# Shared experts of a mixture-of-experts layer: weights held in the array, two token tiles moving

**Trace summary.** One profiled execution on the slowest core, in us unless ns is written; L12 is line 12 of the kernel. 1 busy time (PEld: TensorE's weight loads), 2 busy tenths in 40 slices (PEclk: granted clock), 3 DMA queues, 4 the chain that ended last, 5 costly groups with the idle time before them and its releaser, 6 DMA issues.

```text
span 560.6 us, 11604 instructions
## 1 busy us (share of the span) xinstructions
PE 532.9 (95%) x4468; PEld 390.0 (70%) x4468; DVE 268.3 (48%) x573; ACT 162.4 (29%) x306; POOL 58.8 (10%) x70
## 2 busy tenths in 40 slices
PE   7979999999999989998699999999999999999996
PEld 6667787787888878886477777555555555556774
DVE  3547767767776357888444222122222222222244
ACT  1244434534444315444221111122211221121111
POOL 2000000000000013122102341000000000000450
PEclk9699999999999999999889999999999999999999
DMA  9600000000594076000252115468888778761231
GB/s 302 258 0 20 20 1 19 19 1 18 177 396 196 2 307 261 2 0 1 69 214 76 49 56 212 157 215 289 306 280 284 270 289 311 268 215 63 66 104 66
DMA packets 24457, 82.06 MB, mean 146 GB/s; under 512 B 2881, under 2 KB 16513, under 8 KB 20322
## 3 DMA queue, kind: packets, MB, share of 16 engines
q1 hardware_dynamic: 21536, 75.93, 37.2%
q0 software_dynamic: 1536, 4.20, 2.3%
q10 hardware_dynamic: 1346, 1.38, 0.8%
HBM read 73.11 MB, written 8.39 MB: 145 GB/s over the span
## 4 chain that ended last, share of the span: by engine, by line
PE 86%; DVE 5%; issue 4%; DMA 2%; ACT 1%; POOL 0%; SPq 0%; DVEq 0%; POOLq 0%
PE ps L1626 16%; PE ps L1585 13%; PE ps L1192 11%; PE ps L1653 8%; PE ps L1613 6%; PE ps L1226 5%; PE ps L1245 5%; PE ps L1270 5%; PE ps L1258 3%; PE ps L1463 3%; DMA w_routed<-in_w_qr 2%; PE ps L1241 1%; PE ps L1218 1%; PE ps L1511 1%; DVE w_routed L588 1%
## 5 line engine op out<-in xcount | busy, mean ns | idle before, releaser
L1626 PE MATMUL ps<-w_routed,xnT 128*64 x320 | 93.8, 436 | 0.6 <-issue 0.6
L1585 PE MATMUL ps<-w_shared,xT_all 128*128 128x384 f32 (+1 forms) x256 | 76.6, 444 | 0.0
L1160 ACT COPY hidT<-ps 128x384 f32<-128x384 f32 x36 | 17.2, 479 | 181.0 <-PE ps L1192 176.1
L1626 PEld LDWEIGHTS ps<-w_routed,xnT 128*64 128x64 f32 x320 | 42.0, 137 | 37.4 <-issue 26.1
L1585 PEld LDWEIGHTS ps<-w_shared,xT_all 128*128 128x128 f32 x256 | 48.2, 195 | 18.0 <-issue 2.8
L889 DVE COPY hidT<-ps 128x256 f32<-128x256 f32 x36 | 15.3, 424 | 92.9 <-PE ps L1192 90.2
L1192 PE MATMUL ps<-consts_a,w_routed 128*128 128x128 f32 x400 | 51.7, 275 | 6.2 <-ACT w_routed L1012 2.9
L1192 PEld LDWEIGHTS ps<-consts_a,w_routed 128*128 128x128 f32 x400 | 44.5, 141 | 13.5 <-issue 4.6
L1653 PE MATMUL ps<-w_routed,hidT 128*64 x200 | 47.4, 384 | 0.0
L1626 PE MATMUL ps<-w_shared,xnT 128*64 128x384 f32 (+1 forms) x160 | 46.9, 436 | 0.0
L1626 PE MATMUL ps<-x_up,xnT 128*64 128x384 f32 (+1 forms) x160 | 46.9, 436 | 0.0
(11 more groups left out here) (175 smaller groups left out, 879.4 us busy)
## 6 DMA issues: line engine op xcount, KB each, us to landing
w_routed<-in_w_routed SPq DMA_DIRECT2D x8, 1920.0 KB, 14.1
x_up<-in_w_routed SPq DMA_DIRECT2D x10, 1280.0 KB, 5.7
w_shared<-in_w_routed SPq DMA_DIRECT2D x10, 1280.0 KB, 6.0
b_down<-in_w_routed SPq DMA_DIRECT2D x10, 640.0 KB, 5.5
w_shared<-in_w_routed SPq DMA_DIRECT2D x10, 640.0 KB, 4.9
w_shared<-in_w_shared SPq DMA_DIRECT2D x1, 3840.0 KB, 12.1
w_shared<-in_w_uvo SPq DMA_DIRECT2D x1, 2560.0 KB, 15.5
x_slots<-sil SPq DMA_DIRECT2D x16, 160.0 KB, 2.2
```

What stands on the lines that cost most here:

```text
L1160: act.copy(hidT[:, 0:3, :], ps[:, 4, 0:CA].rearrange("p (c t) -> p c t", t=P)).then_inc(hT_a, 1)
L1585: last = pe.matmul(ps[:, b, 0:hi - lo], xT_all[:, i, k, :], w[:, at:at + hi - lo], start=k == 0, stop=k == KT - 1)
L1626: last = pe.matmul(ps[rows, b, 0:hi - lo], xnT[:, k, rows], w, start=k == 0, stop=k == KT - 1)
```

**Old kernel.**

| what | value |
|---|---|
| median of three runs | 560.95 us (557.5 to 562.01) |
| profiled execution, its own time | 562.37 us |
| span of the profiled execution | 560.6 us |
| TensorE matmul busy | 532.9 us, 95% |
| TensorE weight loads busy | 390.0 us, 70% |
| VectorE busy | 268.3 us, 48% |
| ScalarE busy | 162.4 us, 29% |
| TensorE's share of the chain that ended last | 86% |
| mean granted TensorE clock | 0.982 |

**Reference program.**

```python
# xt: 1024 x 256 (layernormed); sg, su: 2 x 640 x 256; sd: 2 x 256 x 640
sgate = silu(einsum('th,jih->tji', xt, sg))
sup = einsum('th,jih->tji', xt, su)
out = out + einsum('tji,jhi->th', sgate * sup, sd)   # out: the routed experts' sum
return x + out
```

**Modification.** A shared block becomes a pair of tiles with one expert, cut into five pieces of 128 inner values. The expert's gate, up and down weights are loaded in the array, 128 by 128; the transposed tokens of two tiles move, 256 columns. The product comes out with inner values on its partitions, so it is the weight of the down product as it stands: the shared experts' transposes and their copies are gone. The down product of piece m-2 follows the up products of piece m. Five pairs come ahead of the routed units and three behind them. Three buffers and three PSUM banks take the pieces in turn. Two tiles are added to `x_sb` at once, and the last pair's two tiles apart. The counts on which scatters, gathers and weight loads wait are put in terms of pieces.

```diff
+PAIRS = [(j, i) for j in range(NSH) for i in range(0, NT, 2)]
+GF = NT // 2 + 1
+MF = GF * IC
+MN = len(PAIRS) * IC
 ...
+            def shared_up(m):
+                j, i = PAIRS[m // IC]
+                after(pe, up_hid, m - 2)
+                for half_, c in enumerate((0, I)):
+                    for k in range(KT):
+                        at = k * 2 * I + c + m % IC * P
+                        last = pe.matmul(ps[:, UP_BANK[m], half_ * D:(half_ + 1) * D].rearrange("p (n t) -> p n t", n=2),
+                                         w_shared[:, j, at:at + P], xT_all[:, i:i + 2, k, :], start=k == 0, stop=k == KT - 1)
+                last.then_inc(up_ps, 1)
+
+            def shared_down(m):
+                g, c = m // IC, m % IC
+                apart = Y_BANK[g][0] != Y_BANK[g][1]
+                pe.wait_ge(up_hid, m + 1)
+                if c == 0:
+                    after(pe, added, g - 1)
+                for n in range(2):
+                    last = pe.matmul(ps[:, Y_BANK[g][n], n * D:(n + 1) * D], hidT_ring[m % 3][:, n * P:(n + 1) * P],
+                                     w_shared[:, PAIRS[g][0], GU + c * D:GU + (c + 1) * D], ...)
 ...
+            def gated(m):                       # ScalarE
+                act.wait_ge(up_ps, m + 1)
+                after(act, up_hid, m - 1)
+                act.activation(sil_ring[m % 2], ps[:, UP_BANK[m], 0:D], ACT.Silu).then_inc(up_sil, 1)
 ...
+            def product(m):                     # VectorE
+                dve.wait_ge(up_sil, m + 1)
+                dve.tensor_tensor(hidT_ring[m % 3], sil_ring[m % 2], ps[:, UP_BANK[m], D:2 * D], ALU.mult).then_inc(up_hid, 1)
 ...
-            for n in range(1, NF):
-                shared_a(n, n)
-                hidden_T(n - 1)
-                shared_b(n, n)
-                if n == NF - 1:
-                    slots_T(0)
-                shared_down(n - 1, n - 1)
+            for m in range(3, MF):
+                shared_up(m)
+                shared_down(m - 2)
+            slots_T(0)
+            shared_down(MF - 2)
+            shared_down(MF - 1)
 ...
             ahead = pair_a(0, now, True)
-            hidden_T(NF - 1)
+            slots_T(1)
             pair_b(0, now)
-            slots_T(1)
-            shared_down(NF - 1, NF - 1)
+            pe.wait_ge(added, GF)
 ...
-            for t in range(1, NL):
-                n = NF + NU + t
-                shared_a(n, NF + t)
-                hidden_T(n - 1)
-                shared_b(n, NF + t)
-                shared_down(n - 1, NF + t - 1)
-            hidden_T(n)
-            shared_down(n, NF + NL - 1)
+            for m in range(MF + 2, MN):
+                shared_up(m)
+                shared_down(m - 2)
+            shared_down(MN - 2)
+            shared_down(MN - 1)
```

More of the change, by code:

```diff
@@ L46 @@
 ZC = 16
-SHARED = [(j, i) for j in range(NSH) for i in range(NT)]
-NF = NT + 2
-NL = len(SHARED) - NF
+PAIRS = [(j, i) for j in range(NSH) for i in range(0, NT, 2)]
+GF = NT // 2 + 1
+MF = GF * IC
+MN = len(PAIRS) * IC
+UP_BANK = [(0, 1, 2)[m % 3] for m in range(MF)] + [(7, 0, 2)[m % 3] for m in range(MN - MF)]
+Y_BANK = [(5, 5), (4, 4), (5, 5), (4, 4), (5, 5), (1, 1), (3, 3), (4, 5)]
 WARM_UP = 12
@@ L253, in build @@
         y_sb = sb("y_sb", [P, D])
+        hidT_ring = [hid[:, 0:2 * P], hid[:, 2 * P:4 * P], hidT_store[:, 0:2 * P]]
+        sil_ring = [sil[:, 0:2 * P], sil[:, 2 * P:4 * P]]
         got = [xn3, w_shared[:, 0, 0:NT * D].rearrange("p (n d) -> p n d", d=D)]
@@ L258, in build @@
             picked_done rank_ps slots_done scattered uxT_ps uxT ga_ps gb_ps sil_a sil_b hid_a hid_b
-            hT_ps hT_a hT_b y_ps y_done y_out out_ready""".split()
+            hT_ps hT_a hT_b y_ps y_done y_out out_ready up_ps up_sil up_hid add_ps added""".split()
         (tiles_sent, row_in, far_ready, g_step, moe_in, zero_set, zeroed, ws_in, wr_in, late_in, c_xn3, c_xT_ps, c_xT, lg_ps, lg, e_done,
          picked_done, rank_ps, slots_done, scattered, uxT_ps, uxT, ga_ps, gb_ps, sil_a, sil_b, hid_a, hid_b,
-         hT_ps, hT_a, hT_b, y_ps, y_done, y_out, out_ready) = [sem(n) for n in names]
+         hT_ps, hT_a, hT_b, y_ps, y_done, y_out, out_ready, up_ps, up_sil, up_hid, add_ps, added) = [sem(n) for n in names]
         gathered = [sem(f"gathered{i}") for i in range(NT)]
@@ L408, in store_slots @@
             def store_slots(u):
-                sp.wait_ge(y_done, NF + u + 1)
+                sp.wait_ge(y_done, u + 1)
                 sp.dma_start(y_slots[u], y_sb[:]).then_inc(y_out, 16)
@@ L415, in around @@
                     load_slots(u + 3)
-                    sp.wait_ge(gb_ps, NF + u + 2)
+                    sp.wait_ge(gb_ps, u + 2)
                     load_up(u + 3, 1 - u % 2)
                 if u + 2 < NU:
-                    sp.wait_ge(y_ps, NF + u + 1)
+                    sp.wait_ge(y_ps, u + 1)
                     load_dn(u + 2, u % 2)
@@ L430, in _ @@
             load_up(1, 1)
-            sp.wait_ge(gb_ps, NT)
+            sp.wait_ge(up_ps, NT // 2 * IC)
             load_up(0, 0)
-            sp.wait_ge(y_ps, NT)
+            sp.wait_ge(add_ps, NT // 2)
             load_dn(0, 0)
-            sp.wait_ge(gb_ps, NF + 1)
+            sp.wait_ge(gb_ps, 1)
             load_up(2, 0)
@@ L502, in _ @@
                 for i in range(NT):
-                    pool.wait_ge(sil_b, 3 + (k * NT + i) * 6 // (TOPK * NT))
+                    pool.wait_ge(up_hid, 8 + (k * NT + i) * 12 // (TOPK * NT))
                     pool.indirect_dma_start(dram["x_slots"], bass.IndirectOffsetOnAxis(ap=slot_i[:, k, i:i + 1], axis=0),
@@ L509, in _ @@
             for i in range(NT):
-                pool.wait_ge(sil_a, NF + NU + 2 + i // 2)
+                pool.wait_ge(up_hid, MF + 2 + i * 9 // 8)
                 for k in range(TOPK):
@@ L889, in unit_T, with shared_out @@
                 dve.tensor_copy(hidT[:, 3:IC, :], ps[:, 5, 0:I - CA].rearrange("p (c t) -> p c t", t=P)).then_inc(hT_b, 1)
[L891 to L897, removed]
+            def product(m):
+                dve.wait_ge(up_sil, m + 1)
+                dve.tensor_tensor(hidT_ring[m % 3], sil_ring[m % 2], ps[:, UP_BANK[m], D:2 * D], ALU.mult).then_inc(up_hid, 1)
+            def shared_out(g):
+                i = PAIRS[g][1]
+                dve.wait_ge(add_ps, g + 1)
+                dve.tensor_tensor(x_sb[:, i:i + 2, :], x_sb[:, i:i + 2, :],
+                                  ps[:, Y_BANK[g][0], 0:2 * D].rearrange("p (n d) -> p n d", n=2), ALU.add).then_inc(added, 1)
             def routed_out(u):
-                dve.wait_ge(y_ps, NF + u + 1)
+                dve.wait_ge(y_ps, u + 1)
                 after(dve, y_out, 16 * u)
@@ L912, in combine @@
                 return ins
+            for m in range(MF):
+                product(m)
+                if m == 2:
+                    slot_ends()
+                if m == IC:
+                    slots()
+                if m >= IC + 1 and m % IC == 1:
+                    shared_out(m // IC - 1)
             unit(0)
+            shared_out(GF - 1)
             unit_T(0)
-            slot_ends()
             unit(1)
[L918 to L929, removed]
-                routed_out(u)
-            ready = {NL - 4: range(0, 3), NL - 3: range(3, 6), NL - 2: range(6, NT - 1)}
-            for t in range(NL - 1):
-                n = NF + NU + t
[L934 to L945, removed]
+            routed_out(0)
+            with dve.Fori(1, NU - 1) as u:
+                unit_T(u)
+                unit(u + 1)
+                routed_out(u)
+            unit_T(NU - 1)
+            product(MF)
+            routed_out(NU - 1)
+            for m in range(MF + 1, MN):
+                product(m)
+                t = m - MF
+                if t >= IC + 1 and t % IC == 1:
+                    g = m // IC - 1
+                    shared_out(g)
+                    dve.wait_ge(added, g + 1)
+                if t in (5, 7, 12):
+                    for i in {5: (0, 1), 7: (2, 3), 12: (4, 5)}[t]:
+                        combine(i).then_inc(out_ready, 1)
+                if t == MN - MF - 1:
+                    for i in range(NT - 2, NT):
+                        link(combine(i))
@@ L948, in _ @@
+            g = len(PAIRS) - 1
+            for n, i in enumerate(range(NT - 2, NT)):
+                dve.wait_ge(add_ps, g + 1 + n)
+                dve.tensor_tensor(x_sb[:, i, :], x_sb[:, i, :], ps[:, Y_BANK[g][n], n * D:(n + 1) * D], ALU.add
+                                  ).then_inc(out_ready, 1)
         @block.scalar
@@ L1162, in routed_x @@
             def routed_x(u):
-                act.wait_ge(gb_ps, NF + u)
+                after(act, gb_ps, u)
                 act.wait_ge(uxT_ps, u + 1)
                 act.copy(xnT[:], ps[:, 7, 0:D].rearrange("p (k t) -> p k t", k=KT)).then_inc(uxT, 1)
+            def gated(m):
+                act.wait_ge(up_ps, m + 1)
+                after(act, up_hid, m - 1)
```

(84 more changed lines are left out.)

**After the run.** The kernel now needs 1.6% less time.

| | before | after |
|---|---|---|
| median | 560.91 us (557.5 to 562.01, 4 runs) | 551.78 us (551.02 to 552.74, 4 runs) |
| ratio, 95% interval | | 0.9837 (0.9801 to 0.9872) |
| span of the profiled execution | 560.6 us | 549.2 us |
| TensorE matmul busy | 532.9 us | 522.8 us |
| TensorE weight loads busy | 390.0 us | 393.9 us |

The kernel is 9.1 us faster.

What follows compares the result with a forecast made beforehand. TensorE was taken to bound the kernel where the change acts. Terms -8.6 (transposes), -2.4 (end copy wait), +0.4 (add) and +1.8 us (new wait) sum to -8.8 us, giving 552 us, between 547.5 and 557.5.

Steps and rivals of the forecast that it cites:

- The main cause: Last stage's shared blocks: dropping 0.55 us of transposes per block saves 1.08 us a pair, 8.6 us for eight pairs.
- the moved columns stay what they were, and what goes is the transposes: Shared tile pairs on TensorE: 60 passes of 256 columns take 12.96 us, where two blocks took 14.04.
- The copies: Only saving counted for them: TensorE's 2.43 us wait for the copy at the end goes; no wait expected inside stages.
- The loads: Shared up and down passes: a 190 ns weight load stays hidden under a 216 ns pass.
- The rival: Waits ahead of 80 up and down pieces stop early loads, 0.19 us each: +15.2 us, about 567 us; slower given 0.08.
- The new wait: Ahead of the second routed unit, TensorE waits for the last shared add: about 1.8 us with the signals.
- One more add: At the kernel's end, an additional add costs about 0.4 us.

**Why the prediction was right.**

The forecast was 552 us and the measured median 551.78; the sum was -8.8 us and the measured difference -9.1. The mechanism was right; that the two numbers lie 0.3 us apart is in part luck, as the last point shows.

**The main cause.** The kernel is faster because 80 transposes of the shared experts' hidden values, 0.11 us each on TensorE, are gone from stretches that TensorE fills without a gap. That is 8.8 us, forecast at 8.6. With two transposes a piece put back on TensorE alone the kernel took 559.35 us, 7.6 us more than the changed kernel; in its trace every piece is 0.22 us longer, and the stretch from the first shared product on 8.2 us. It stayed 2.4 us under the kernel before beside it, which took 561.71: the smaller terms below come to -1.4 us, and 0.6 us of the transposes put back cost nothing, since they lay behind the last up product. With the old operand order kept and only the transposes and copies left out it took 550.92 us, as fast as the whole change. So the step "the moved columns stay what they were, and what goes is the transposes" was right, in its mechanism and in its size: the up products' passes took 76.6 us before and 76.9 after.

**The copies.** The forecast gave the dropped copies no time of their own inside the stages. Put back on ScalarE and VectorE alone, 14.3 us of them, they left the time at 550.64 us. Waiting for them cost nothing inside the stages either: the trace of before shows no such wait there. They counted in one place, at the end, where TensorE had waited 2.43 us for the last of them; that wait is gone, as forecast.

**The loads.** That the additional weight loads would stay hidden held. They take 194 ns in the mean and a pass 216 ns, and the traced passes follow one another at 0.216 us (eight in 1.73 us) through every wait of a piece. The rival was that the wait ahead of each of 80 up and down pieces keeps the next load from running early, 0.19 us each. It did not come: no TensorE idle time stands ahead of the shared products. The Trainium skill, page "TensorE: Matmul & The Clock Gate", section "Step-by-step: what each phase is for", says that the engine can pull a weight load ahead of matmuls still in flight; the trace agrees, 61.7 us of loads beside 76.9 us of passes with no idle time.

**The new wait.** Forecast at 1.8 us, it was 1.6. Its reason was half told: with the wait for the shared add moved 2.7 us of work later, TensorE still stood for 0.8 us, for ScalarE's copy of the next unit's tokens. So half of the 1.6 us goes with the add, and the other half stays for that copy, which the 2.16 us of down product that used to lie there had covered.

**The end.** One more add was put at 0.4 us. The second add takes 0.33 us of the chain, and the first starts 0.28 us after TensorE's last product, because VectorE is still adding routed results: 0.6 us together.

**What the sum left out.** Two things, both small, and both made the traced kernel faster than the sum. The 0.58 us for which TensorE stood ahead of the first routed unit, put down to its weights, which landed at that moment, are gone: the scatters are paced by pieces now, the last starts 7.1 us earlier, and so do the loads behind it. With the old pacing and the shorter front, as in the run that only left out transposes and copies, the weights came 0.9 us too late. And the first shared products lost less to the low clock: 24 passes took 6.96 us against 8 x 0.216 x 3 = 5.18 at full clock, a loss of 1.78, where 16 passes of before took 6.69 against 4.31, a loss of 2.38. That is 0.6 us between these two executions. It is not shown to be the change's: the other three traces of the new form lose 1.8 to 1.9 us there, but the old form without transposes and copies loses 1.8 as well (16 passes in 6.10 us).

Summed over the two traces from the first shared product on: -8.8 - 2.43 + 1.6 + 0.6 - 0.58 - 0.6 = -10.2 us, and the traces show -10.3. The medians differ by 9.1, because the two profiled executions lay 1.5 us above and 0.8 us below theirs. Runs of nearly the same mean granted clock stand nearer to the traces: the kernel before took 561.6 us in the median of six runs at 0.985, beside the experiments, and the changed kernel 551.6 in three at 0.984, 10.0 us less. So the forecast left out about 1 us, and the difference between the medians happens to hide it.

**What to carry to other kernels.**

Where TensorE runs without a gap, count what the new form does to its moved columns and passes first: here an operand order that puts out the transposed product directly was worth the transposes it drops, and nothing for being another order. Price a transpose by its share of the chain (0.11 us here) and not by the length of its record, and copies on engines with time to spare at nothing, as the 14.3 us of them here, but for the place where TensorE waits for the last of them. At each seam between two stages, ask which work used to cover the other engines' latency there: dropping or moving it opens a wait, and a step that other engines pace themselves by (here the scatters) has to move with it.

**What the runs showed of the hardware that was not expected.**

The record of a transpose of the hidden values is 273 ns long in the median, and five of them take 0.55 us of the chain, 0.11 us each. The Trainium skill, page "TensorE: Matmul & The Clock Gate", section "Part 4: PE-mode transpose", gives about 275 ns for one of 128 by 128, in bf16, in a kernel; the length of the float32 record here agrees, but it was not what one costs.

The granted clock fell near the start of the stage in all six traces, each time after a short idle time of TensorE, and not at the same place. Stretches of before, of after, and of the old form without transposes (us, then busy us and records of TensorE, weight loads, VectorE, ScalarE, GpSimd, then the clock, the share of DMA time, GB/s):

```profile
282.00:284.00 2.00, 2.00 (x4) 1.09 (x4) 1.79 (x7) 0.00 (x0) 0.00 (x0) 0.50 0.98 415
284.00:286.00 2.00, 2.00 (x5) 1.06 (x4) 1.76 (x9) 0.00 (x0) 0.00 (x0) 0.66 1.02 430
```

```profile
280.00:282.00 2.00, 2.00 (x5) 1.65 (x6) 1.40 (x5) 0.26 (x1) 0.00 (x0) 0.50 1.04 438
282.00:284.00 2.00, 2.00 (x8) 1.63 (x8) 1.73 (x9) 0.47 (x1) 0.00 (x0) 0.72 1.00 422
```

```profile
284.00:286.00 2.00, 2.00 (x18) 2.00 (x18) 1.26 (x6) 0.00 (x0) 0.00 (x0) 1.00 0.91 392
286.00:288.00 2.00, 2.00 (x6) 1.11 (x6) 1.19 (x5) 0.00 (x0) 0.00 (x0) 0.57 0.23 93
```

Before and after, TensorE had waited 2.4 us ahead of 278.28 and 277.00, and the clock went to 0.50 (1.2 GHz) after it resumed. In the third it had waited 2.4 us too, kept 1.00 (2.4 GHz) behind that, waited 0.5 us for the router near 283.5, and fell to 0.57 from 286 on, so that 16 passes took 6.10 us instead of 4.31. The shared passes that it hits lose 1.8 to 2.4 us, wherever it falls; a microsecond of difference in one such stage is not the change's before that is taken off.

The spread of one kernel's runs goes with the mean granted clock. With the transposes put back a run took 554.07 us at 0.997, 556.52 at 0.991, 559.33 to 559.48 in three runs at 0.985, 561.00 at 0.982 and 563.86 at 0.976. That is as much as the whole gain of this change, so runs are best compared at the same clock.
